# Around the output projection: other places for statistics and rows, a later residual spill, nine chunks on the first tokens

**Trace summary.** How to read it: one execution, slowest core, us unless ns; L and a number is a source line. 1 busy time by engine, 2 the same in 40 slices (tenths; PEclk the granted TensorE clock), 3 DMA queues, 4 the chain that set the end, 5 groups by cost and what they waited for, 6 DMA issues and landing times.

```text
span 2342.3 us, 27795 instructions; the slowest of 8 cores (2338.5 to 2342.3 us)
## 1 busy us (share of the span) xinstructions
PE 2240.7 (96%) x10208; PEld 1000.2 (43%) x10208; DVE 946.5 (40%) x1442; ACT 596.3 (25%) x880; POOL 181.8 (8%) x344
## 2 busy tenths in 40 slices
PE   3899989999999999899999999999999989999999
PEld 1343434444444443334444444444444434444444
DVE  4778863333333225740324112411331275444443
ACT  2463655445444434421111111111111100000000
POOL 1000000000000100011000000000000000000000
PEclk7999989999999999999999999999999989999999
DMA  9633434444444563699544444444444436565652
GB/s 152 174 55 57 70 61 74 73 72 75 78 73 73 92 107 64 99 216 185 93 72 73 75 77 73 73 73 77 76 72 73 76 59 126 118 117 108 116 109 63
DMA packets 64083, 213.71 MB, mean 91 GB/s; under 512 B 7120, under 2 KB 11216, under 8 KB 63952
## 3 DMA queue, kind: packets, MB, share of 16 engines
q0 software_dynamic: 52032, 178.28, 47.2%
q1 hardware_dynamic: 11920, 33.66, 4.0%
HBM read 373.40 MB, written 16.78 MB: 167 GB/s over the span
## 4 chain that ended last, share of the span: by engine, by line
PE 84%; DVE 9%; issue 2%; DMA 2%; ACT 2%; DVEq 0%; SPq 0%; ACTq 0%; POOLq 0%
PE ps L279 62%; PE ps L494 18%; DVE rc L545 2%; DMA wring<-w 2%; PE ps L446 1%; DVE att L548 1%; DVE xcv L548 1%; DVE sc L605 1%; DVE lnx L548 0%; PE ps L303 0%; DMA h_sb<-h 0%; PE ps L296 0%; ACT xcv L806 0%; DVE rc L573 0%; DVE sc L598 0%
## 5 line engine op out<-in xcount | busy, mean ns | idle before, releaser
L279 PE MATMUL ps<-xcv,wring 128*128 128x512 bf16 x4608 | 1015.6, 380 | 13.9 <-DMA wring<-w 7.0
L279 PEld LDWEIGHTS ps<-xcv,wring 128*128 128x128 bf16 x4608 | 450.1, 98 | 561.9 <-issue 23.5
L279 PE MATMUL ps<-lnx,wring 128*128 128x512 bf16 x1536 | 341.8, 381 | 3.6 <-DVE sc L598 3.6
L279 PE MATMUL ps<-att,wring 128*128 128x512 bf16 x1152 | 269.3, 390 | 26.9 <-DVE att L548 25.6
L678 DVE TENSOR_TENSOR rd<-sc,ps 128x1024 bf16<-128x1024 bf16 x54 | 65.9, 1221 | 561.9 <-PE ps L279 561.9
L494 PE MATMUL ps<-x_sb,wring 128*128 128x512 bf16 x1024 | 234.0, 382 | 3.6 <-DVE x_sb L721 3.6
L279 PEld LDWEIGHTS ps<-lnx,wring 128*128 128x128 bf16 x1536 | 150.9, 98 | 186.9 <-issue 7.4
L954 ACT ACTIVATE sc<-ps 128x1024 bf16<-128x1024 f32 x54 | 55.3, 1024 | 662.6 <-PE ps L279 662.6
L997 POOL DMA_DIRECT2D wring<-w x212 | 112.0, 528 | 1276.2 <-PE ps L279 878.7
L279 PEld LDWEIGHTS ps<-att,wring 128*128 128x128 bf16 x1152 | 113.5, 100 | 174.4 <-issue 48.2
L494 PEld LDWEIGHTS ps<-x_sb,wring 128*128 128x128 bf16 x1024 | 100.8, 99 | 126.8 <-issue 7.9
(11 more groups left out here) (151 smaller groups left out, 1728.6 us busy)
## 6 DMA issues: line engine op xcount, KB each, us to landing
wring<-w POOLq DMA_DIRECT2D x212, 512.0 KB, 5.2
wring<-wk POOLq DMA_DIRECT2D x30, 512.0 KB, 5.5
wring<-wv POOLq DMA_DIRECT2D x30, 512.0 KB, 5.4
x_sb<-x SPq DMA_DIRECT2D x2, 4096.0 KB, 37.8
wring<-wq POOLq DMA_DIRECT2D x16, 512.0 KB, 5.1
wring<-wg POOLq DMA_DIRECT2D x16, 512.0 KB, 5.2
wring<-wo POOLq DMA_DIRECT2D x16, 512.0 KB, 7.0
res<-x_sb SPq DMA_DIRECT2D x8, 1024.0 KB, 42.7
```

The lines of the kernel that those rows point to most:

```text
L279: mm = E.matmul(bank(bk), wv[:, c * 128:(c + 1) * 128], rhs(c), start=(c == 0), stop=(c == NCH - 1), skip_group_check=True)
```

**Timings so far.**

| | us |
|---|---|
| median of 3 runs (lowest to highest) | 2445.98 (2343.43 to 2723.25) |
| time of the profiled execution | 2343.87 |
| its span on the slowest core | 2342.3 |
| TensorE busy | 2240.7 (96%) |
| VectorE busy | 946.5 (40%) |
| ScalarE busy | 596.3 (25%) |

**Task.**

```python
h = layernorm(x)                        # x: 4 x 2048 x 2048
x_conv = silu(causal_conv(h, conv_w) + conv_b)
q, k, v = l2norm(h @ Wq.T), l2norm(h @ Wk.T), h @ Wv.T
gate = sigmoid(x_conv @ gate_w.T + gate_b)
S[t] = gamma * S[t-1] + k[t] * v[t]     # per head, 16 heads of 128
y = (gate * S * q) @ Wo.T
x = x + layernorm(y) * ln_w + ln_b      # residual
h = layernorm(x)
hidden = fwht(silu(h @ W1.T) * (h @ W3.T))   # 8192 wide
x = x + hidden @ W2.T
```

**Patch.** The number of chunks done in two passes, F0, goes from 10 to 9, so one more chunk is joint. In the output projection the statistics of the group before stand behind 12 of a group's 16 matmuls, where they stood behind 8; the residual's statistics come one group earlier (from w = 18), and ScalarE makes its part of the rows of the first half's x behind w = 25, where it was w = 27. The spill of the residual waits for the linear products of both passes and of the first joint chunk, where it waited for the last update of the residual.

```diff
-F0 = 10
+F0 = 9
 NOP = 2 * F0 + FCH - F0
 XPAIR_WO = {17 + p: p for p in range(8)}
-XSTAT_WO = {19 + p: p for p in range(8)}
+XSTAT_WO = {18 + p: p for p in range(8)}
 XPAIR_F = {1: [0, 1], 2: [2], 3: [3, 4], 4: [5], 5: [6, 7]}
 XSTAT_F = {2: [0, 1], 3: [2], 4: [3, 4], 5: [5], 6: [6, 7]}
 ROWS_F = 6
 MULT_PAIR = {0: [0], 2: [1], 4: [2], 5: [3], 6: [4], 7: [5]}
-MULT_APPLY = {1: [7], 4: [8], 7: [9]}
+MULT_APPLY = {1: [7], 4: [8]}
@@ tensor
-                part(YB[w % 4], wbuf(LWO[d, s]), lambda c: tok(att, c, s), 0, 8)
+                part(YB[w % 4], wbuf(LWO[d, s]), lambda c: tok(att, c, s), 0, 12)
                 ystat(w - 1)
-                part(YB[w % 4], wbuf(LWO[d, s]), lambda c: tok(att, c, s), 8, 16).then_inc(S["wo"], 1)
+                part(YB[w % 4], wbuf(LWO[d, s]), lambda c: tok(att, c, s), 12, 16).then_inc(S["wo"], 1)
                 if w in XSTAT_WO:
                     xstat(0, 2 * XSTAT_WO[w])
                     xstat(0, 2 * XSTAT_WO[w] + 1)
@@ scalar
                 if w in XPAIR_WO:
                     x_out(0, 2 * XPAIR_WO[w])
                     x_out(0, 2 * XPAIR_WO[w] + 1)
-                if w == 27:
+                if w == 25:
                     E.wait_ge(S["pxs"], NCH)
                     E.wait_ge(S["vnm"], 5)
                     rows(5, half(sc, 0), half(rb, 0), half(rb, 1), 6)
@@ sync
-            E.wait_ge(S["yx"], 2 * NCH)
+            E.wait_ge(S["fl"], 2 * F0 + 2)
             for q in range(8):
                 E.dma_start(out=d_res[2 * q:2 * q + 2].rearrange("c p t -> p c t"),
```

**Estimate beforehand.** TensorE, busy 96% of the span, was taken as the bound, so only stalls around the output projection could be won back: -6.0 - 1.5 - 7.0 + 7.1 = -7.4 us from 2343.4, so 2336 us, range 2328 to 2344.

**After the run.** New time over old: 0.9946, so faster.

The changed kernel took 2331.28 us (median) against 2343.77 us before. The ratio is 0.9946, with a 95% interval of 0.9926 to 0.9965: 0.5% faster, clear of its interval and within 2%. The profiled execution spans 2329.7 us on its slowest core, 12.6 us less than before.

What follows compares the result with a forecast made beforehand.

Steps and rivals of the forecast that it cites:

- Head of the first pass: Start of the first pass: normalisation begun two output chunks, about 10.8 us, earlier covers TensorE's waits for normalised input, minus 6.0 us.
- Groups of the projection: Output projection: moved and earlier statistics remove waits such as 0.22 us per chunk, about minus 1.5 us in all.
- the later spill: Second pass: with the residual spill behind both passes, the eight waits for weights go, minus 7.0 us.
- nine chunks: Head of the second pass: first pass ends a chunk sooner, so the 0.66 us wait becomes about 7.7 us, plus 7.1.
- The other side: Joint chunks starved by the spill beside them (7 us kept), second pass's head waiting some 10 us: 2347 us.

**Why the prediction was right, and which of its terms were wrong.**

The main cause of the measured gain is the part of the change in the output projection, above all the rows of the first half's x made behind group 25 in place of 27. The projection's edits alone, on the kernel before, took it from 2343.65 to 2329.49 us, -14.2 us, more than the whole change (-12.5 us by the medians). With only the rows put back to group 27 in the changed kernel, 8.4 us came back (2339.70 against 2331.28 us).

**The total.** 2336 us was forecast, with a range of 2328 to 2344 us; 2331.28 us was measured, inside it. Faster by well under 2% was right. The gain was 12.5 us where 7.4 us was forecast; the missing 5 us are in the two terms of the projection, both of them sized too small.

**Head of the first pass: -6.0 us forecast, mis-sized.** The mechanism was right: VectorE's rows, begun two groups earlier, let the normalised input be there when the first pass begins, and TensorE starts it without a break. How much earlier was read wrong, without harm: 10.8 us was forecast, two groups of 5.4; the rows begin 24.3 us ahead of the pass (907.98 to 932.25 us) in place of 15.8 (920.26 to 936.03 us), 8.5 us earlier, since the groups passed over, 26 and 27, have no statistics of the residual behind them and take 3.9 us each. The size of the term was taken from the idle times, 6.0 us in three waits. From the first matmul to the first Hadamard product the stretch shrank from 19.15 to 10.36 us, 8.8 us. Most of the difference is the clock: with some 2 us of idle time around each pair of matmuls the granted clock fell to 0.50 of full speed from 944 to 950 us in the kernel before, and the 34 matmuls behind the last wait took 9.72 us in place of 7.5. Another 0.5 us is hidden in the three brackets, 0.16 us in each, as the next term shows. Here a string of short waits cost its idle time and the slow matmuls behind it.

**Groups of the projection: -1.5 us forecast, mis-sized.** Waits of 0.22 us per group were counted. The groups with two statistics went from 5.41 to 4.75 us from start to start, 0.66 us each and 4.6 us over seven. The brackets show the idle time of TensorE ahead of an instruction, measured from the modelled end of the one before; a matmul is shown for 0.38 us but the next starts 0.216 us after it when nothing stops it (32 of them in 6.91 us). So every wait here hides some 0.16 us of its cost, and the second statistic of the pair, late by another 0.28 us (0.50 us behind the first in place of 0.22), has no bracket at all. The Trainium skill, in "TensorE: Matmul & The Clock Gate", section "Wait — 56ns, not 53.3ns?", gives 215.7 ns from start to start for 512 columns at the full clock; this trace agrees, with 0.216 us. The Trainium skill, in "Perfetto Trace Analysis", section "Tensor Engine Instruction (MATMUL, LD_WEIGHTS)", says that the end shown for a matmul is an estimate and not observed; the 0.38 us shown beside 0.216 us between starts fits that.

What held the groups up was ScalarE, in the order of its own work: it squares the residual into one of two buffers, which TensorE's statistics free, and it stood still for TensorE seven times, 16.0 us in all, before it could copy the next group of y. Its waits in the kernel before, 868 to 915 us:

```profile
ACT sv L925 <- PE ps L406: 16.0, 7, 2.4
```

In the changed kernel this line is gone. With only the place of y's statistics put back from 12 to 8 matmuls the line stays away, and the changed kernel took 2330.45 us with groups of 4.75 us. With the residual's statistics and the rows put back and the 12 kept, ScalarE stands still again:

```profile
ACT sv L925 <- PE ps L406: 11.0, 7, 1.6
```

and yet the groups stayed at 4.75 us, and the kernel took 2339.34 us, as with the rows alone put back (2339.70). One move removes the cause, the other gives enough room to hide it, so each alone does it. No run undid both at once with the rest of the change in place; that both together are worth 4.6 us is read from the two traces.

**Second pass: -7.0 us for the later spill, then +7.1 us for nine chunks.** Taken in this order both are near what was measured. With the projection's part in place and ten chunks, the later spill alone took the kernel from 2329.49 to 2322.19 us, -7.3 us; nine chunks on top of it then cost 9.1 us (2331.28). Together that is +1.8 us where +0.1 us was forecast. The nine chunks were sized 2.0 us too small: the wait at the head of the second pass was forecast, the lower clock behind it was not (0.58 of full speed on average from 1015 to 1020 us, and 1.3 to 2.5 us lost, by core, in the first chunk behind it). And neither term is what its edit is worth by itself, as four kernels show, all with the projection's part in place:

| us | spill early | spill behind both passes |
|---|---|---|
| ten chunks in two passes | 2329.49 | 2322.19 |
| nine chunks | 2331.38 | 2331.28 |

The later spill is worth 7.3 us with ten chunks and nothing that can be told from the spread of the runs with nine. Nine chunks cost 1.9 us with the early spill and 9.1 us with the late one. One wait takes the place of the other: with nine chunks VectorE is not ready with the second pass's input, and TensorE stands at the head of the pass (8.3 us beyond its work). That the weight loads, held back by the early spill, catch up in that time is the likely reason, argued from the waits that follow. With ten chunks and the early spill the loads are behind and TensorE waits 6.7 us for them, with nine and the early spill 0.5 us. The one price that stays in the changed kernel is the head wait of 6.9 us in four steps, with the half clock behind it; putting back the tenth chunk alone leaves 0.65 us of it, for 2322.19 us, the fastest of all kernels run. So the change as a whole gives back part of its gain: the nine chunks undo what the later spill could have brought.

**The other side.** The forecast named as the strongest way to a slower kernel that the late spill would starve the joint chunks, for 2347 us. It did not: beside the spill the transfer engines were busy all the time and the chunks still took 14.25 us from one pair of Hadamard products to the next, against 14.24 us in the kernel before, where the spill was over by then (1129.50 to 1143.74 us). In the changed kernel, a stretch with the spill in it (DMA share 1.05, granted clock 1.00), and the two pairs of Hadamard products:

```profile
1100.00:1120.00 20.00, 19.89 (x92) 9.04 (x93) 1.22 (x1) 3.85 (x4) 1.59 (x3) 1.00 1.05 236
```

```profile
1102.95 0.59 PE L446 MATMUL ps<-rd,h_sb 128*128 128x512 bf16 x2
...
1117.20 0.59 PE L446 MATMUL ps<-rd,h_sb 128*128 128x512 bf16 x2
```

A joint chunk uses each weight for 32 matmuls, a chunk of a pass for 16, so the loads have twice the time.

**What to carry to other kernels.**

Size a wait of TensorE from start to start across the whole stretch, up to a mark behind it that does the same work in both kernels, and not by adding the idle times: the overlap of neighbouring matmuls and the lower clock behind a string of short waits are missing from them (6.0 us of idle time was worth 8.8 us). Two changes to the waits of one stretch are priced together, or in a stated order: when one puts a new wait ahead of an old one, the old one may be paid for already, as the spill's 7.3 us were. And where an engine that works in order copies results away for the critical one, look at what it stands waiting for itself: here a buffer freed one group earlier did as much for the groups as moving the statistics that waited.

**What the runs showed of the hardware that was not expected.**

- The granted clock fell to half (1.2 of 2.4 GHz) while TensorE waited three times for 2 us with two matmuls between the waits: 0.50 from 944 to 950 us in the kernel before. At the head of the changed kernel's second pass it was 0.58 on average over 1015 to 1020 us. Waits for weights of 0.3 to 1.5 us between groups of 16 matmuls, over 40 us of the second pass before, left it at 1.00.
- Loads of 512 KB of weights took 16.9 us to land in the kernel before, where the spill moved beside them, and 6.0 us in the changed one, where the spill began only at 1096 us (medians, 985 to 1100 us). The Trainium skill, in "DMA: Bandwidth & Descriptors", section "Queues, rings and completion order", says that a DMA engine takes turns between its queues packet by packet; the loads (one queue) and the spill (another) moving side by side, the loads slower, fit that, though no run here shows the turns themselves.
